# Fold of the right-hand sides in two halves, and the product with the solved values behind solve and update

**Trace summary.** One profiled execution on the slowest core, in us unless ns is written; L12 is line 12 of the kernel. 1 busy time (PEld: TensorE's weight loads), 2 busy tenths in 40 slices (PEclk: granted clock), 3 DMA queues, 4 the chain that ended last, 5 costly groups with the idle time before them and its releaser, 6 DMA issues. The chain is left out here.

```text
span 9321.9 us, 395978 instructions
## 1 busy us (share of the span) xinstructions
PE 5546.8 (60%) x159637; PEld 4293.9 (46%) x159637; DVE 7190.3 (77%) x8670; ACT 2898.7 (31%) x5296; POOL 4881.2 (52%) x2994
## 2 busy tenths in 40 slices
PE   6554445544545444545544554888888888886380
PEld 3233333333333333333333333777777777774250
DVE  5488989888888888888888896777777777772533
ACT  5534343333434334343343432111111111113120
POOL 4355555555555555555555552555555555550446
PEclk9777676776767667676676766999999999999595
DMA  3333333333333333333333333777777777773010
GB/s 93 130 106 112 105 122 111 115 111 112 118 104 121 111 110 116 107 118 109 117 111 106 121 110 116 228 228 227 226 229 227 227 228 226 228 228 109 17 38 25
DMA packets 934577, 1282.19 MB, mean 138 GB/s; under 512 B 379300, under 2 KB 566080, under 8 KB 901360
## 3 DMA queue, kind: packets, MB, share of 16 engines
q1 hardware_dynamic: 806128, 842.34, 31.0%
q10 hardware_dynamic: 119808, 429.97, 12.0%
q0 software_dynamic: 8192, 2.75, 0.1%
HBM read 671.44 MB, written 617.22 MB: 138 GB/s over the span
## 5 line engine op out<-in xcount | busy, mean ns | idle before, releaser
L764 POOL TENSOR_TENSOR wc_q_rot<-wc_q_s,wc_tab 128x512 f32<-128x512 f32 x512 | 938.7, 1833 | 2338.2 <-ACT wc_q_s L678 2322.9
L607 PE MATMUL wc_p_t<-wc_ident,wc_k_rot 128*128 128x128 f32 x2048 | 466.5, 403 | 1781.4 <-DVE wc_k_rot L770 1781.4
L1198 POOL TENSOR_TENSOR ac_state<-ac_state,ac_decay 128x1024 f32<-128x1024 f32 x512 | 989.2, 1932 | 823.2 <-PE ac_p_h L1064 823.2
L607 PEld LDWEIGHTS wc_p_t<-wc_ident,wc_k_rot 128*128 128x128 f32 x2048 | 368.5, 208 | 1825.3 <-DVE wc_k_rot L770 1825.3
L786 DVE TENSOR_TENSOR wc_ea<-wc_ea,wc_s_tmp 128x120 f32<-128x120 f32 (+14 forms) x960 | 1119.7, 1166 | 33.1
L782 DVE TENSOR_TENSOR wc_s_tmp<-wc_raw,wc_ea 128x120 f32<-128x120 f32 (+14 forms) x960 | 1074.4, 1119 | 27.6
L770 POOL TENSOR_TENSOR wc_q_rot<-wc_q_rot,wc_q_tmp 128x512 f32<-128x512 f32 x512 | 1049.6, 2070 | 20.1
L1064 PE MATMUL ac_p_h<-ac_state,ac_kq_in 64*64 64x64 f32 x32768 | 746.4, 225 | 410.8 <-DVE ac_rest L1225 303.5
L1160 ACT ACTIVATE ac_u<-ac_p_u 128x256 f32<-128x256 f32 x1024 | 392.5, 383 | 1788.8 <-PE ac_p_u L1081 1786.5
L1220 DVE TENSOR_TENSOR ac_p_h<-ac_p_h,ac_g_in 128x512 f32<-128x512 f32 x1024 | 716.4, 700 | 275.4 <-PE ac_p_h L1064 208.5
L766 POOL TENSOR_TENSOR wc_q_tmp<-wc_q_s,wc_tab 128x512 f32<-128x512 f32 x512 | 908.6, 1775 | 0.0
(11 more groups left out here) (240 smaller groups left out, 11186.1 us busy)
## 6 DMA issues: line engine op xcount, KB each, us to landing
qd<-wc_kq_t ACTq DMA_DIRECT2D x256, 1024.0 KB, 4.6
ac_kq_in<-qd SPq DMA_DIRECT2D x1024, 256.0 KB, 3.9
kd<-wc_k_rot ACTq DMA_DIRECT2D x256, 512.0 KB, 2.6
ac_k_in<-kd SPq DMA_DIRECT2D x256, 512.0 KB, 4.2
od<-wc_solved SPq DMA_DIRECT2D x256, 256.0 KB, 2.5
td<-wc_solved SPq DMA_DIRECT2D x1024, 64.0 KB, 2.1
ac_t_in<-td SPq DMA_DIRECT2D x1024, 64.0 KB, 2.9
ac_p_in<-od SPq DMA_DIRECT2D x256, 256.0 KB, 3.9
```

Source lines behind the costliest of these rows:

```text
L607: last = pe.transpose(p_t[h // 4][:, P * (h % 4):P * (h % 4) + P], k_rot[p][:, h, :, :, :].rearrange("p i x f -> p (i x f)"), ident[:, :])
L764: own.did(eng.tensor_tensor(dst[:, :, :, x, :], src[:, :, x, :].unsqueeze(2).broadcast_to([P, H, HI, HALF]), tab[:, 0, :, :, :], ALU.mult))
L1198: po.tensor_tensor(part, part, decay[p][:, heads, :].rearrange("p h l -> p l h").unsqueeze(3) .broadcast_to([P, LO, 2 * HQ, DK]), ALU.mult ...
```

**Timings so far.**

| what | value |
|---|---|
| time, median of 3 (lowest to highest) | 9321.0 us (9315.4 to 9330.1) |
| the profiled execution's time / its span | 9323.7 us / 9321.9 us |
| from one `read_state` of quarter 0 to the next (the turn from 7009.43 us) | 10.26 us |
| busy from 6000 to 6150 us: TensorE, VectorE, GpSimd, ScalarE | 126.8, 118.0, 85.7, 26.1 us |
| granted TensorE clock in that stretch, share of full speed | 1.00 |
| 7000 to 8000 us: VectorE before `rest` on `read_out` (L1225 on L1109) | 40.2 us in 98 waits |
| 7000 to 8000 us: VectorE before the scaling on `read_state` (L1220 on L1064) | 78.1 us in 207 waits |
| 7000 to 8000 us: VectorE before `add` on `update` (L1237 on L1096) | 73.6 us in 183 waits |
| 7000 to 8000 us: TensorE before `read_state` on `rest` (L1064 on L1225) | 114.1 us in 194 waits |

**Computes.**

```python
def step(S, inp):
    q_t, k_t, v_t, b_g, b_beta = inp
    S = S * jnp.exp(b_g)[..., None, None]
    kv = jnp.einsum('mbhk,mbhkv->mbhv', k_t, S)
    dv = (v_t[None] - kv) * b_beta[..., None]
    S = S + k_t[..., :, None] * dv[..., None, :]
    o_t = jnp.einsum('mbhk,mbhkv->mbhv', q_t, S)
    return (S, o_t)
S0 = jnp.zeros((M, B, H, DK, DV), jnp.float32)
_, ys = jax.lax.scan(step, S0, (qt, kt, vt, gt, bt))
o = jnp.einsum('tmbhv,hm->bthv', ys, mode_w)
```

**Change tried.**

`read_out` takes a half as argument and handles only the two quarters of that half, 16 matmuls. The half of quarters 0 and 1 is the last thing in the chunk's own turn, the half of quarters 2 and 3 stands behind `solve` and `update` in the first part of the next turn. `add_out` stands behind `solve(n, 0)` and `update(before, 3)` instead of ahead of them. The semaphore `folded` becomes two, one for each half, and VectorE waits for the first before it writes `rest` of quarter 0 and for the second before quarter 2.

```diff
-        keys_scaled, updated, added, decayed, folded, out_done, o_copied, o_stored = (
+        keys_scaled, updated, added, decayed, out_done, o_copied, o_stored = (
...
+        folded = two("folded")
...
-            def read_out(n):
-
-                wait(rest_ready, n * 4 + 4)
-                wait(o_copied, n)
+            def read_out(n, half):
+
+                wait(rest_ready, n * 4 + (2 * half + 2))
+                if half == 0:
+                    wait(o_copied, n)
                 for e in range(E):
                     for hi in range(HI):
-                        for q in range(4):
+                        for q in range(2 * half, 2 * half + 2):
...
-                last.then_inc(folded, 1)
+                last.then_inc(folded[half], 1)
...
                 read_state(n, 0, first)
                 if not first:
-                    read_out(before)
                     solve(before, 3)
                     update(before, 2)
+                    read_out(before, 1)
                 read_state(n, 1, first)
-                if not first:
-                    add_out(before)
                 solve(n, 0)
                 if not first:
                     update(before, 3)
+                    add_out(before)
                 read_state(n, 2, first)
                 solve(n, 1)
                 update(n, 0)
                 read_state(n, 3, first)
                 solve(n, 2)
                 update(n, 1)
+                read_out(n, 0)
...
-            read_out(TURNS - 1)
             solve(TURNS - 1, 3)
+            read_out(TURNS - 1, 1)
             add_out(TURNS - 1)
...
-                if q == 0:
-                    ve.wait_ge(folded, n)
+                if q % 2 == 0:
+                    ve.wait_ge(folded[q // 2], n)
```

More of the change, by code:

```diff
@@ L942, in across_chunks @@
             sem(x) for x in ("products", "scaled", "rest_ready", "u_done", "u_copied"))
-        keys_scaled, updated, added, decayed, folded, out_done, o_copied, o_stored = (
-            sem(x) for x in ("keys_scaled", "updated", "added", "decayed", "folded", "out_done", "o_copied", "o_stored"))
+        keys_scaled, updated, added, decayed, out_done, o_copied, o_stored = (
+            sem(x) for x in ("keys_scaled", "updated", "added", "decayed", "out_done", "o_copied", "o_stored"))
+        folded = two("folded")
         pe_passed, sp_passed = sem("pe_passed"), sem("sp_passed")
```

**Estimate beforehand.** TensorE and VectorE, handing work to and fro, were to bound the 256 across-chunk turns of 10.26 us; the new turn summed to 10.24, likeliest 10.29 with group switches, 8 us more in all: 9329 us, range 9235 to 9385.

**Effect.** The edit cost 2.5% of the run time.

The changed kernel takes 9557.6 us (median of 4, 9550.7 to 9560.5), the kernel before 9323.4 us in the same comparison: 1.025 times the time, 95% interval 1.0233 to 1.0268. That is 234 us more, or 0.91 us in each of the 256 turns. Outside the across-chunk stage the two profiles agree.

A forecast was written before the change was run, and what follows sets the result against it.

The forecast's parts named there:

- The chain through ScalarE: Across-chunk stage: output copy, store issue, then first-solution copy, 1.54 us after the late product, put the second solve at 6.63 us.
- Half of the fold is half of its time: On TensorE, half of the fold was to take 0.54 of 1.08 us.
- the gap at the end of the turn: TensorE's 0.63 us wait for the last right-hand sides, into which the 0.54 us half fold was to just fit.
- The mis-sized term: The half fold's 0.54 us in the turn's sum, putting the end of the product with solved values at 4.94 us.
- the sum of 10.24: Predicted across-chunk turn: fourth state product at 7.92 us plus 2.32 to the next turn; 10.29 us called likeliest.
- The turn's time is the sum of durations at the clock seen before: Across-chunk turn summed from the earlier profile's durations, 10.24 us, with no term for a changed clock.
- the delay of the second solve by 0.39 us: On TensorE, second solve at 6.63 us against 6.24 before, yet the fourth state product at 7.92 against 7.94.
- VectorE's wait of 0.4 us for the fold goes: In the across-chunk turn, VectorE's wait of about 0.4 us for the fold was to vanish.
- The rival, slower side: Whole kernel slower by over 0.2%, chance 0.32; the range ended at 9385 us.
- The prediction's only rival: ScalarE's store issue does not hold up its copy: turn about 9.8 us, kernel about 9210; chance of faster 0.31.

**Why the prediction was wrong.**

The prediction was 9329 us, within 9235 to 9385, with no change likeliest; measured were 9558 us, 234 us more than the 9323 before.

**The main cause** is the new place of the product with solved values, behind solve and update. With that product put back and the two half folds kept, the kernel took 9298 us, 26 us less than before; with the product alone moved, it took 9782 us. ScalarE copies the output and issues its store as soon as this product is done, and only then copies the first solution of the turn, for which TensorE's second solve waits: 1.00 us of idle time in every turn of the changed kernel. The loss has two parts. At full clock a turn takes 10.74 instead of 10.26 us, and when the idle time was filled with 0.86 us of matmuls of constants that nothing reads, the kernel took 9474 us, so about 150 us of the loss are this longer turn with what waits for loads. At least the other 83 us are lower clock: they went when TensorE was given more to do.

Point by point:

- *The chain through ScalarE was 1.54 us from the product's end to the copy's end, and would hold the second solve.* Right to the hundredth: the product ended at 7214.07, the copy at 7215.61. The solve was put at 6.63 us into the turn and came at 6.80.
- *Half of the fold is half of its time, 0.54 us, and just fits into the gap at the end of the turn.* This step failed. A half fold took 1.07 us, as the whole one did (1.08). The fold writes the 32 output rows of each quarter through a column group of its own, and the whole fold goes round all four groups, a half fold round two; a round took 0.11 us either way, and both folds have 8 rounds. On four groups, in 4 rounds, the same 16 records took 0.64 us. The Trainium skill, "TensorE: Matmul & The Clock Gate", section "Part 3: Packing small matmuls — row/col tiling", says that small matmuls at different tile positions run concurrently in the array; with 0.64 against 1.07 us, and records on different groups starting 0.007 us apart, the traces agree. The mis-sized term shows twice in the sum: the product with solved values ended 5.12 us into the turn and not at 4.94, and from the fourth state product to the next turn it was 2.63 us instead of 2.32. With these two the sum of 10.24 comes to 10.73 us; measured at full clock, 10.71 to 10.76. So the split took nothing off the cost of the late product: with the whole fold left in its old place and only the product late, the usual turn at full clock was 10.75 us.
- *The turn's time is the sum of durations at the clock seen before.* The prediction took this for granted without a reason, and it failed. Before the change the granted clock was 1.00 in this stage. After it, from 7000 to 8000 us, it was 0.96 on average, and 37 of 133 turns took about 12.2 us; in one of them the clock was at 1.2 GHz for most of 4 us. Each fall began 1.4 to 2.6 us behind the end of the wait for ScalarE's copy. The prediction counted the delay of the second solve by 0.39 us and took it as made up two steps later; it did not ask what the idle 1 us ahead of it would do to TensorE's clock. Filling that idle time brought the clock back to 1.00. The Trainium skill, "TensorE: Matmul & The Clock Gate", section "Part 1: The HAM clock gate (the "warmup" mystery)", says of this clock: "the default state is throttled, and activity releases the throttle"; the run with the filled wait, more work in less time, agrees.
- *VectorE's wait of 0.4 us for the fold goes.* Right: it is in no row after. But VectorE's wait for state products, ahead of which the half folds now stand, grew from 78.1 to 195.1 us in 1000 us (to 164.7 with the half folds alone). With the half folds alone the gain is here: the fourth state product comes 0.40 us earlier, and 0.30 is given back at the end of the turn.
- *The rival, slower side.* The prediction's only rival was on the faster side (9210 us, ScalarE's chain overlapping). It gave slower by over 0.2% a chance of 0.32 but ended its range at 9385 us, about 60 us above the kernel before, although it had TensorE's second solve held back by a new wait in every turn; a wait of 1 us that nothing makes up is 256 us.

The two errors do not add up simply. With the half folds on four groups, near the duration that the sum had, two turns came down to 10.31 and 10.36 us, but the kernel took 9907 us: the granted clock over the whole kernel was 0.72 to 0.73, against 0.79 for the changed kernel. TensorE had less work there beside the same wait. It fits this that the longer half folds on two groups hold part of the clock up by keeping TensorE busier, and also that the late product took 9782 us with the whole fold on four groups and 9558 with the two halves on two; as a cause it is not shown.

The wait for ScalarE was not the only thing that the late product caused. With ScalarE copying the first solution before the output, the wait and the falls of the clock were gone, and the kernel still took 9464 us instead of the 9298 of the early product. The next load of `p_in`, an input of this product, must wait for the product, the loads behind it are issued later, and the turn's first solve waited for its input `t_in`: 59.8 us in 1000 us.

What stays open: what exactly makes the clock fall. With the product in its old place and the whole fold issued first for quarters 0 and 1, then for 2 and 3 (9474 us in a single execution), there were falls (granted clock 0.97) although TensorE was busy for 0.86 of the time and its waits were no longer than 0.63 us, while the kernel before, busy for 0.85, had almost none (2 of 145 turns). With ScalarE copying the first solution first, TensorE was busy for 0.89 of the time, as in the changed kernel, and waited up to 1.4 us for `t_in`, and yet the clock stayed at 1.00. So neither the busy share nor the length of the longest wait tells the kernels apart. Shown is only that the falls of the changed kernel begin behind the wait for ScalarE's copy, and that filling this wait took them away.

**What to carry to other kernels.**

Before an instruction group is moved later on one engine, list what every other engine does in program order behind its signal: here a copy and a store issue on ScalarE and the loads of the next chunk stood behind it, and either alone held up a solve. Half the instructions are half the time only if each half goes round as many column groups as the whole does; a tiled product is better cut so that each part still goes round all of them. Here such half folds were run with the late product alone, where the lower clock made the kernel slower; beside the early product they were not run. And where TensorE runs at full clock with little to spare, a new wait may cost twice, once as time and once as clock; the durations in the profile before hold only for the clock in that profile.

**What was not expected of the hardware.**

- 16 fold records on two column groups took 1.07 us, on four 0.64; 32 in the usual order 1.08. A round over the groups took 0.11 us with two groups as with four. 32 records with the groups used in pairs took 1.54, less than two half folds one after the other, because the second pair started 0.47 us into the fold, while the first was still at work.
- 12 matmuls (24 records, 0.86 us) in each turn that compute nothing of use made the kernel 83 us faster (9474 against 9558 us), by keeping the granted clock at 1.00.
- Folds that took less of TensorE's time went with a lower clock, beside the same wait: over the whole kernel 0.79 with half folds of 1.07 us, 0.72 to 0.73 with half folds of 0.64.
